# Moving the attention's first counts, its line of destination scores and its guard into the program of layer 3

## The chip, the cores and the metric

The kernel runs on one core of one Trainium2 chip. Its time is the device time of one execution in microseconds (us), of which the median over several runs is told. A core has five engines with programs of their own: TensorE (PE; its weight loads are shown as PEld), VectorE (DVE), ScalarE (ACT), GpSimd (POOL) and SyncE (SP), and 16 DMA engines that serve the queues of SP, ScalarE and GpSimd. Engines meet at semaphores only.

## The reference

A graph of 6250 nodes with 128 features and 106,250 edges (two directions of 50,000 random edges, and a loop at each node) goes through three message-passing layers and one graph attention, each of the two parts with a residual and a layer norm:

```
for l in range(3):
    m = concat([x[src], x[dst], edge_attr]) @ Wm[l].T + bm[l]
    x = leaky_relu(segment_sum(m, dst), 0.01)
x1 = layernorm(x_in + leaky_relu(x, 0.01))
h = x1 @ W;  a_src = h @ att_src;  a_dst = h @ att_dst
e = leaky_relu(a_src[src] + a_dst[dst], 0.2)
alpha = softmax of e over the edges of each dst
out = layernorm(x1 + segment_sum(alpha * h[src], dst) + bias)
```

## The kernel before

Nodes are padded to 6272, which are NB = 49 blocks of P = 128. A matrix of edge counts between blocks lies in HBM (`counts`), and sums over edges are matmuls with it: it is read in pieces of PH = 7 source blocks (128 partitions) by ND = 3 destination blocks, 672 KB each, PC = 7 pieces to a quad. A quad is GQ = 4 destination blocks; the first block of a quad is not dense but summed from gathered edge rows (GT = 18 tiles). There are NQA = 13 quads, number 0 to 12; quad 12 is the last and has two blocks only (47 and 48). Layers 2 and 3 are one program (`l == 1`, line 984) that goes through NQ2 = 26 turns Q, 13 for each layer. In turn Q, TensorE does the count matmuls of quad Q (`group`), with the steps for the nodes of quad Q-1 in between (`node_step`).

For layer 3 those steps are a relay of engines. ScalarE takes the sums out of PSUM (`take`, L1098 and L1099); TensorE does the linear matmuls (`linear`, L1457 to L1459); ScalarE copies them to `feat` (L1107); VectorE does the nonlinearity (L1284, L1298); TensorE turns the rows (L1467); VectorE adds the residual (L1303), which has come by a DMA from x (L1105, issued by ScalarE once the stores of the quad before have landed, `last_stored`), and normalizes (L1307 to L1317); TensorE turns back (L1476), ScalarE copies (L1121), TensorE multiplies by W (L1485), ScalarE copies (L1124) and VectorE forms both scores of each node (L1323, L1326), after which ScalarE issues the store of `table_h` (L1126). A last step weighs the rows for the attention: ScalarE takes two exponentials (`exponentials`, L1078 and L1079), VectorE multiplies (`weigh`, L1357 to L1368), ScalarE rounds to 16 bits (`high`, L1085), VectorE forms the rest (L1372), and SP stores the result (`keep_weighted`, L1175). For quad q this last step is run beside the relay of quad q+1: in VectorE's program `weigh(q)` stands ahead of `node_steps` of the next quad, in ScalarE's `high` stands behind the copy to `feat`.

A program ends with a meeting of all engines (lines 984, 1575, 1793 in the trace). After layers 2 and 3 come three that do nothing on this data (each engine reads a flag and skips them), then a small one, the guard (L1811 to L1846): TensorE turns the destination scores `a_dst` to one line, ScalarE copies it, SP stores it to HBM, waits for the landing (L1811) and reads it back into all partitions as `row` (L1815, two broadcasts). At the same time VectorE finds the largest and smallest source score and decides whether the short form of the attention may be used (`short`). The last program is the attention. Each engine first reads `short`. For each piece of counts, SP reads it (L1945, four buffers), ScalarE makes a step for each of its seven blocks from `row` (L2174), VectorE splits the counts by it into two masks (L2010, L2013), and TensorE multiplies both with the weighted rows (L2125); GpSimd gathers weighted rows of edges (L1961), which are summed at L2146. Each quad ends with a normalization and a store.

The order on each engine is the order in which the program is written. A DMA is issued by the engine that names it, and that engine goes on once it is issued; a wait ahead of it holds everything that follows on the same engine.

## Time and profile before

| | us |
|---|---|
| median of 3 runs (1718.11 to 1721.16) | 1718.4 |
| profiled execution | 1712.24 |
| its span | 1710.5 |
| last layer-3 count matmuls | near 1181 |
| first matmul of the attention | 1232.83 |

The profile is of one execution. Times in its rows count from the start of the span. "Busy" is the time in which an engine works; the idle time shown in brackets ahead of an instruction is put down to what ended it.

### The profile page before, as it was taken

The numbers are of one execution on the slowest core, as the hardware profiler recorded it, in microseconds if no ns is written. First come the engines' busy times: TensorE is split into PE (matmuls) and PEld (weight loads), VectorE is DVE, ScalarE is ACT, GpSimd is POOL, SyncE is SP. The second block draws the span as 40 slices with busy tenths as digits, with TensorE's granted clock in tenths as the row PEclk, the third lists the DMA queues.
The fourth block names the chain that finished last, engine by engine and source line by source line (L and its number), as shares of the span: only waits on it lengthen the run. The fifth ranks groups of instructions, "written<-read, shape, count | busy, mean of one in ns | idle before, by whom it ended". The sixth has DMA issues, their size and how long they took to land. (4 is left out here: it accounts for less than half of the span.)

```text
span 1710.5 us, 30400 instructions
## 1 busy us (share of the span) xinstructions
PE 1481.8 (87%) x11516; PEld 1107.6 (65%) x11516; DVE 1167.9 (68%) x2470; ACT 849.3 (50%) x1747; POOL 1069.1 (62%) x970
## 2 busy tenths in 40 slices
PE   5387888988887999999898999996299999999995
PEld 4266677776775555555554655654188888888884
DVE  7798999999996311111123455455389999999996
ACT  3355666566665200000002222223388888888885
POOL 6378788887881477777647767762425566545650
PEclk9689999999898999999898999997599999999998
DMA  4356766766765988888697999983656677666661
GB/s 156 114 205 213 257 237 241 250 239 217 254 228 195 358 270 275 274 265 282 193 287 217 280 285 299 277 254 103 229 179 197 206 225 218 210 202 200 211 195 45
DMA packets 209308, 386.66 MB, mean 226 GB/s; under 512 B 22105, under 2 KB 179751, under 8 KB 204032
## 3 DMA queue, kind: packets, MB, share of 16 engines
q1 hardware_dynamic: 136868, 258.16, 45.7%
q0 software_dynamic: 39584, 107.06, 20.4%
q10 hardware_dynamic: 32700, 19.37, 3.7%
q8 instruction: 95, 1.56, 0.4%
q14 instruction: 61, 0.50, 0.1%
HBM read 299.21 MB, written 85.29 MB: 225 GB/s over the span
## 5 line engine op out<-in xcount | busy, mean ns | idle before, releaser
L1041 POOL DMA_INDIRECT shared<-rows_hi_lo,edge_pairs x432 | 426.8, 988 | 219.8 <-issue 119.2
L2125 PE MATMUL bank<-weighted,shared 128*128 128x258 f16 x2352 | 393.9, 273 | 0.0
L2125 PE MATMUL wide<-weighted,shared 128*128 128x258 f16 x1274 | 335.1, 274 | 30.3 <-DVE shared L2010 25.7
L2174 ACT ACTIVATE att_steps<-feat,steep_src 128x384 bf16<-128x384 f32 (+1 forms) x637 | 326.8, 590 | 55.5 <-DVE shared L2010 48.0
L1961 POOL DMA_INDIRECT acc<-weighted_rows,edge_pairs x188 | 217.9, 1159 | 213.5 <-PE wide L2146 116.0
L903 ACT CAST count_stage<-wide 128x784 f16<-128x784 f32 x296 | 238.5, 812 | 148.2 <-PE wide L828 143.6
L2125 PEld LDWEIGHTS bank<-weighted,shared 128*128 128x128 f16 x2352 | 229.8, 98 | 30.4
L867 PE MATMUL bank<-zs,count_stage 128*128 128x256 f16 x1813 | 246.9, 279 | 0.3 <-PE bank L845 0.3
L828 PE MATMUL wide<-shared 128*128 128x196 f16 x1184 | 159.0, 261 | 68.8 <-DVE shared L737 66.4
L867 PEld LDWEIGHTS bank<-zs,count_stage 128*128 128x128 f16 x1813 | 178.4, 100 | 24.3 <-issue 0.5
L1534 PE MATMUL wide<-l_piece,weighted 128*128 128x384 f16 (+1 forms) x1092 | 185.5, 325 | 6.2 <-DMA l_piece<-counts 3.1
L1534 PE MATMUL wide<-l_piece,acc 128*128 128x384 f16 (+1 forms) x1092 | 185.5, 324 | 0.0
L687 POOL DMA_INDIRECT shared<-rows_hi_lo,edge_pairs x120 | 151.6, 1264 | 36.6 <-issue 34.1
L828 PEld LDWEIGHTS wide<-shared 128*128 128x128 f16 x1184 | 106.3, 101 | 102.1 <-DVE shared L737 95.8
L2125 PEld LDWEIGHTS wide<-weighted,shared 128*128 128x128 f16 x1274 | 123.0, 98 | 54.2 <-DVE shared L2010 28.1
L2010 DVE TENSOR_TENSOR shared<-shared,att_steps 128x1536 f16<-128x1536 f16 (+3 forms) x182 | 148.4, 816 | 13.3 <-PE bank L2125 12.2
L2013 DVE TENSOR_TENSOR shared<-shared 128x1536 f16<-128x1536 f16 (+3 forms) x182 | 149.9, 823 | 6.3
L1534 PEld LDWEIGHTS wide<-l_piece,weighted 128*128 128x128 f16 x1092 | 103.9, 100 | 75.4 <-issue 13.4
L1534 PEld LDWEIGHTS wide<-l_piece,acc 128*128 128x128 f16 x1092 | 104.2, 100 | 71.6 <-issue 15.8
L735 DVE TENSOR_TENSOR shared<-edge_keys,iota_pairs 128x1568 f16<-128x1568 f16 x148 | 143.2, 968 | 0.0
L737 DVE TENSOR_TENSOR shared<-edge_keys,iota_pairs 128x1024 f16<-128x1024 f16 x148 | 101.2, 684 | 0.0
L1107 ACT COPY feat<-wide 128x512 f32<-128x512 f32 (+2 forms) x26 | 14.6, 560 | 167.2 <-PE wide L1459 119.1
(299 smaller groups left out, 2077.4 us busy)
## 6 DMA issues: line engine op xcount, KB each, us to landing
l_piece<-counts SPq DMA_DIRECT2D x144, 672.0 KB, 5.1
shared<-counts SPq DMA_DIRECT2D x108, 672.0 KB, 4.4
counts<-count_stage SPq DMA_DIRECT2D x37, 1568.0 KB
shared<-rows_hi_lo,edge_pairs POOLq DMA_INDIRECT x552
weighted_rows<-weighted SPq DMA_DIRECT2D x11, 518.0 KB, 8.1
rows_hi_lo<-zs SPq DMA_DIRECT2D x7, 448.0 KB, 3.0
rows_hi_lo<-weighted SPq DMA_DIRECT2D x7, 448.0 KB, 6.2
acc<-weighted_rows,edge_pairs POOLq DMA_INDIRECT x188, 4.0
```

Source lines behind the costliest of these rows:

```text
L687: pool.indirect_dma_start(edge_row(g, t), None, ztab[0], bass.IndirectOffsetOnAxis(ap=gpairs[:, LG[g], t, 0:1].bitcast(U32), axis=0)).then ...
L735: nc.vector.tensor_tensor(cols[:, v, :, :, :], key[:, 0, :, :].unsqueeze(2).to_broadcast([P, BG // 2, CW, 2]), iota2[:].unsqueeze(1).to_br ...
L828: mm = nc.tensor.matmul(wide[n % 2][:, g * 256:g * 256 + CW], lows[:, b % NV, m // 2, :, m % 2], cols[:, b % NV, m // 2, :, m % 2], start= ...
L867: mm = nc.tensor.matmul(got[:, 0:2 * D], stage[:, d % NS, b * P:(b + 1) * P], zs[:, b, :, :].rearrange("p k f -> p (k f)"), start=(b == 0) ...
L903: nc.scalar.copy(to[:, u, :, :, :], wide[u % 2][:].rearrange("p (g n) -> p g n", g=UG)[:, :, 0:CW].rearrange("p g (b w) -> p g b w", w=GW) ...
L1041: pool.indirect_dma_start(rows16[:, t, :], None, ztab[k], bass.IndirectOffsetOnAxis(ap=gpairs[:, j, t, 0:1].bitcast(U32), axis=0)).then_in ...
L1534: mm = nc.tensor.matmul(bank[v][:, d0 * P:z * P], halves[k][:, b, part, :], piece_of(c)[:, 0:z - d0, h * P:(h + 1) * P], start=(b == 0 and ...
L1961: pool.indirect_dma_start(edge_row(i).bitcast(I32), None, wtab, bass.IndirectOffsetOnAxis(ap=gpairs[:, j, t, 0:1].bitcast(U32), axis=0)).t ...
L2010: nc.vector.tensor_tensor(pos, p_in, steps[:, s % NV, 0:n, 0:hn, :].rearrange("p s b n -> p s (b n)"), ALU.min).then_inc(pos_ready, 1)
L2013: nc.vector.tensor_tensor(masks[:, s % NV, 1, 0:n, 0:hn, :].rearrange("p s b n -> p s (b n)"), p_in, pos, ALU.subtract).then_inc(rest_read ...
L2125: mm = nc.tensor.matmul(bank[2 * (d + 1) + kind][:, 0:2 * HE], masks[:, s % NV, kind, d, h, :], wh[:, b, kind * 2 * HE:(kind + 1) * 2 * HE ...
L2174: st = nc.scalar.activation(steps[:, s % NV, 0:n, h, :], row_q, ACT.Relu, bias=steep_src[:, b:b + 1], scale=STEEP)
```

## The change

Nothing of what is computed changes. Moved into the program of layers 2 and 3 are the first four reads of the attention's counts, the turning, storing and broadcasting of the destination scores, now in two parts (blocks 0 to 46 as soon as quad 11 has its scores, blocks 47 and 48 at the end), and the whole guard, whose own program goes. The attention's buffers for these pieces, its `row` and the guard's small tiles use room in `shared`, `feat` and `dst`, which is free by then. For the last quad the order is another: the `table_h` store of quad 11 is issued after ScalarE has taken the sums of quad 12; the x rows of quad 12 are read by SP, not by ScalarE; VectorE forms x times degree of quad 12 ahead of the scores of quad 11; and the weighing of quad 11 is cut in two, `weigh_high` between normalization and scores of quad 12 and `weigh_low` behind them. The exponentials wait for `hw_ready` (the products are there) instead of `low_ready`. The scaled rows of quad 12 are kept in other tiles. Indentation is cut by twelve blanks; lines that only moved to a new scope are left out.

```diff
@@ -428,6 +428,7 @@
         nc.vector.memset(top_ref[:], 0.0)
+        nc.vector.memset(short[:].bitcast(F32), 0.0)
@@ -961,6 +962,21 @@
         scale_of = {1: unit, 2: unit2}
+        NS = 4
+        n_piece = NS * ND * PH * P
+        room16 = shared[:].bitcast(F16)
+        att_piece = room16[:, 0:n_piece].rearrange("p (c s n) -> p c s n", c=NS, s=ND)
+        att_got = [sem(f"att_piece_got{c}") for c in range(NS)]
+        across, line_ready, line_out, row_in, rest_in = (sem("a_dst_in_psum"), sem("line_ready"), sem("line_stored"), sem("row_in"),
+                                             sem("row_rest_in"))
+        guard_step, guard_turned = sem("guard_step"), sem("guard_in_psum")
+        line_dram = nc.dram_tensor("a_dst_line", [NB, P], F32).ap()
+        row = feat
+        B_END = GQ * NJ - 1
+        W_END = NB - B_END
+        a_lines = [dst[0:B_END, 0:P], dst[0:W_END, P:2 * P]]
+        neg_src, ends = dst[:, 2 * P:2 * P + NB], dst[:, 3 * P:3 * P + 2]
+        range2, inside = dst[0:1, 3 * P + 4:3 * P + 6], dst[0:1, 3 * P + 8:3 * P + 10]
@@ -1024,6 +1040,13 @@
+    def scaled_rows(q, kind):
...
+        _, _, _, w = of_quad(q)
+        if q == NQA - 1:
+            return (x_deg, y_lin)[kind][:, QP * P // 2:QP * P // 2 + w.stop]
+        return (lead, hb)[kind][:, w]
@@ -1074,16 +1097,29 @@
                     if q:
-                        act.wait_ge(low_ready, 2 * q)
+                        act.wait_ge(hw_ready, 2 * q)
...
                 def high(q, kind):
-                    _, _, _, w = of_quad(q)
...
                     nc.scalar.copy(half(blocks.start, blocks.stop, kind, 0),
-                                   (lead, hb)[kind][:, w].rearrange("p (k f) -> p k f", f=D)).then_inc(high_ready, 1)
+                                   scaled_rows(q, kind).rearrange("p (k f) -> p k f", f=D)).then_inc(high_ready, 1)
...
+                def keep_h(q):
...
+                    a, z, _, _ = of_quad(q)
+                    blocks = quad_blocks(q)
+                    act.wait_ge(hc, 3 * q + 2)
+                    act.dma_start(table_h[blocks.start * P:blocks.stop * P, :].rearrange("(k p) f -> p k f", p=P),
+                                  hrow[:, a:z, :]).then_inc(last_stored, 16)
...
+                def keep_line(part):
...
+                    n = a_lines[part].shape[0]
+                    act.wait_ge(across, part + 1)
+                    nc.scalar.copy(a_lines[part], bank[1][0:n, part * P:(part + 1) * P]).then_inc(line_ready, 1)
@@ -1097,9 +1133,11 @@
                     nc.scalar.activation(sums[v][:, d], bank[v][:, d], ACT.Copy, scale=scale_of[k][:, 3:4]).then_inc(taken, 1)
+                    if k == 2 and q == NQA - 1:
+                        keep_h(q - 1)
...
                         exponentials(q - 1)
-                    if k == 2:
+                    if k == 2 and q < NQA - 1:
@@ -1112,7 +1150,9 @@
                         return
-                    if q:
+                    if q == NQA - 1:
+                        keep_line(0)
+                    elif q:
@@ -1122,12 +1162,16 @@
                     nc.scalar.copy(hrow[:, a:z, 0:D], bank[6][:, w].rearrange("p (k f) -> p k f", f=D)).then_inc(h_ready, 1)
-                    act.wait_ge(hc, 3 * q + 2)
-                    act.dma_start(table_h[rows, :].rearrange("(k p) f -> p k f", p=P), hrow[:, a:z, :]).then_inc(last_stored, 16)
+                    if q < NQA - 2:
+                        keep_h(q)
...
                     take(Q)
+                high(NQA - 2, 0)
+                high(NQA - 2, 1)
+                keep_h(NQA - 1)
                 exponentials(NQA - 1)
+                keep_line(1)
@@ -1188,8 +1232,30 @@
                         keep_weighted(Q - 3 - NQA)
-                for q in range(NQA - 3, NQA):
-                    keep_weighted(q)
+                keep_weighted(NQA - 3)
+                a, z, _, _ = of_quad(NQA - 1)
+                end = quad_blocks(NQA - 1)
+                sp.wait_ge(last_stored, 32 * (NQA - 1))
+                sp.dma_start(resid[:, a:z, :], x[end.start * P:end.stop * P, :].rearrange("(k p) f -> p k f", p=P)).then_inc(res_got, 16)
+                sp.wait_ge(deg_ps, NQ2)
+                sp.wait_ge(y_ps, NQ2 - 1)
+                for c in range(NS):
+                    sp.dma_start(att_piece[:, c, :, :], counts.rearrange("s l n -> l s n")[
+                        :, 0:ND, c * PH * P:(c + 1) * PH * P]).then_inc(att_got[c], 16)
+                line_all = line_dram.rearrange("(a b) p -> a (b p)", a=1)
+                sp.wait_ge(line_ready, 1)
+                sp.wait_ge(y_done, NQA - 1)
+                sp.dma_start(line_dram[0:B_END, :], a_lines[0]).then_inc(line_out, 16)
+                sp.wait_ge(line_out, 16)
+                sp.dma_start(row[:, 0:ND * P], line_all[:, 0:ND * P].partition_broadcast(P)).then_inc(row_in, 16)
+                sp.dma_start(row[:, ND * P:B_END * P], line_all[:, ND * P:B_END * P].partition_broadcast(P)).then_inc(rest_in, 16)
+                keep_weighted(NQA - 2)
+                keep_weighted(NQA - 1)
+                sp.wait_ge(line_ready, 2)
+                sp.wait_ge(y_done, NQA)
+                sp.dma_start(line_dram[B_END:NB, :], a_lines[1]).then_inc(line_out, 16)
+                sp.wait_ge(line_out, 32)
+                sp.dma_start(row[:, B_END * P:NP], line_all[:, B_END * P:NP].partition_broadcast(P)).then_inc(rest_in, 16)
@@ -1317,11 +1383,16 @@
                     nm.then_inc(x1_ready, 1)
+                    if q == NQA - 1:
+                        weigh_high(q - 1)
+                    if q == NQA - 2:
+                        first_step(Q + 1)
+                    unused = lead if q == NQA - 2 else x1t
...
                         nc.vector.tensor_tensor_reduce(
-                            out=x1t[:, i * P:(i + 1) * P], in0=hrow[:, i, 0:D], in1=att_row[:, 0, :], scale=1.0, scalar=0.0,
+                            out=unused[:, i * P:(i + 1) * P], in0=hrow[:, i, 0:D], in1=att_row[:, 0, :], scale=1.0, scalar=0.0,
@@ -1334,7 +1405,7 @@
                     nc.vector.tensor_scalar(wh_src[:, blocks], hrow[:, a:z, D], STEEP, None, ALU.mult)
-                    nc.vector.tensor_tensor(hb[:, w].rearrange("p (k f) -> p k f", f=D), hrow[:, a:z, 0:D],
+                    nc.vector.tensor_tensor(scaled_rows(q, 1).rearrange("p (k f) -> p k f", f=D), hrow[:, a:z, 0:D],
@@ -1349,16 +1420,36 @@
-                def weigh(q):
...
-                    a, z, _, w = of_quad(q)
+                def guard_link(n, ins):
+                    ins.then_inc(guard_step, 1)
+                    dve.wait_ge(guard_step, n)
...
+                def src_ends():
...
+                    guard_link(1, nc.vector.tensor_scalar(neg_src, a_src[:], -1.0, None, ALU.mult))
+                    nc.vector.tensor_reduce(ends[:, 0:1], a_src[:], AX.X, ALU.max)
+                    nc.vector.tensor_reduce(ends[:, 1:2], neg_src, AX.X, ALU.max).then_inc(guard_step, 1)
...
+                def guard():
...
+                    dve.wait_ge(guard_turned, 1)
+                    guard_link(3, nc.vector.tensor_reduce(range2, bank[0][0:1, 0:2 * P].rearrange("p (k n) -> p k n", k=2),
+                                                          AX.X, ALU.max))
+                    nc.vector.tensor_scalar(inside[:, 0:1], range2[:, 0:1], top_ref[0:1, 0:1], UP, ALU.subtract, ALU.is_le)
+                    guard_link(4, nc.vector.tensor_scalar(inside[:, 1:2], range2[:, 1:2], top_ref[0:1, 0:1], DOWN, ALU.add, ALU.is_le))
+                    guard_link(5, nc.vector.tensor_tensor(inside[:, 0:1], inside[:, 0:1], inside[:, 1:2], ALU.mult))
+                    nc.vector.tensor_tensor(short[:], inside[:, 0:1], fast[:], ALU.mult)
...
+                def weigh_high(q):
...
+                    a, z, _, _ = of_quad(q)
...
                     dve.wait_ge(link, 5 + 3 * q + 2)
-                    rows = hb[:, w].rearrange("p (k f) -> p k f", f=D)
-                    nc.vector.tensor_tensor(lead[:, w].rearrange("p (k f) -> p k f", f=D), rows,
+                    rows = scaled_rows(q, 1).rearrange("p (k f) -> p k f", f=D)
+                    nc.vector.tensor_tensor(scaled_rows(q, 0).rearrange("p (k f) -> p k f", f=D), rows,
@@ -1367,10 +1458,14 @@
+                def weigh_low(q):
...
+                    blocks = quad_blocks(q)
...
                         nc.vector.tensor_tensor(half(blocks.start, blocks.stop, kind, 1),
-                                                (lead, hb)[kind][:, w].rearrange("p (k f) -> p k f", f=D),
+                                                scaled_rows(q, kind).rearrange("p (k f) -> p k f", f=D),
@@ -1378,13 +1473,18 @@
                         bounds()
-                    if Q:
+                    if 0 < Q < NQ2:
                         first_step(Q - 1)
-                    if Q - 2 >= NQA:
-                        weigh(Q - 2 - NQA)
+                    if NQA <= Q - 2 < NQ2 - 2:
+                        weigh_high(Q - 2 - NQA)
+                        weigh_low(Q - 2 - NQA)
...
                         node_steps(Q - 1)
-                weigh(NQA - 1)
+                src_ends()
+                weigh_low(NQA - 2)
+                guard()
+                weigh_high(NQA - 1)
+                weigh_low(NQA - 1)
@@ -1547,8 +1647,29 @@
                     group(Q)
+                def turn_a_dst(part):
...
+                    pe.wait_ge(operand_ready, NQA + part)
+                    pe.wait_ge(taken, NQ2 - 1)
+                    if part:
+                        pe.wait_ge(line_ready, 1)
+                    b, n = part * B_END, a_lines[part].shape[0]
+                    nc.tensor.transpose(bank[1][0:n, part * P:(part + 1) * P], a_dst[:, b:b + n], ident[:]).then_inc(across, 1)
...
+                def turn_ends():
...
+                    pe.wait_ge(guard_step, 2)
+                    pe.wait_ge(taken, NQ2)
+                    for i in range(2):
+                        tr = nc.tensor.transpose(bank[0][0:1, i * P:(i + 1) * P], ends[:, i:i + 1], ident[:])
+                    tr.then_inc(guard_turned, 1)
...
                     node_step(c, NQ2 - 1)
+                    if c == 1:
+                        turn_a_dst(0)
+                turn_a_dst(1)
+                turn_ends()
@@ -1790,62 +1911,6 @@
...
-            def _(sp):
-                sp.wait_ge(line_ready, 1)
-                sp.dma_start(line_dram, a_line[:]).then_inc(line_out, 16)
-                sp.wait_ge(line_out, 16)
...
-                link(nc.vector.tensor_tensor(short[:], inside[:, 0:1], fast[:], ALU.mult))
@@ -1944,10 +2006,14 @@
-                    for g in range(NQA * PC):
+                    for g in range(NS, NQA * PC):
                         read(g)
...
-                    sp.sem_inc(s_tick, 1)
+                    with sp.If(way(sp)):
+                        sp.wait_ge(row_in, 16)
+                        sp.wait_ge(rest_in, 32)
+                        for c in range(NS):
+                            sp.wait_ge(got[c], 16)
@@ -2216,7 +2282,7 @@
                 if q == 0 and m == NM:
-                    act.wait_ge(rest_in, 16)
+                    act.wait_ge(rest_in, 32)
@@ -2238,8 +2304,7 @@
     with act.Else():
-        act.wait_ge(row_in, 16)
-        act.wait_ge(rest_in, 16)
+        act.sem_inc(s_tick, 1)
```

## Rows read from the trace of the kernel before

**Rows 1.** The page, part 1: busy time, share of the span, instructions, by engine.
```profile
PE 1481.8 (87%) x11516; PEld 1107.6 (65%) x11516; DVE 1167.9 (68%) x2470; ACT 849.3 (50%) x1747; POOL 1069.1 (62%) x970
```

**Rows 2.** Chain of waits, 1180 to 1234 us: start us, length us, what.
```profile
1215.10 16.11 DMA shared<-counts
```

**Rows 3.** Timeline, end of layer 3: start us, length us, engine, line, output<-input [idle before <-releaser].
```profile
1182.10 0.58 ACT L1124 COPY l_hrow<-bank 128x512 f32<-128x512 f32 x1 [1.37 <-PE bank L1485]
...
1184.54 0.38 ACTq L1126 DMA_DIRECT2D table_h<-l_hrow  x1
...
1186.35 1.19 PE L1457 MATMUL wide<-dst,w 128*128 128x256 f32 x2 [4.08 <-ACT dst L1099]
...
1187.33 0.39 ACTq L1105 DMA_DIRECT2D shared<-in_x  x1
...
1189.88 0.37 ACT L1107 COPY feat<-wide 128x256 f32<-128x256 f32 x1 [2.62 <-PE wide L1459]
...
1192.01 0.42 DVE L1284 SCALAR_TENSOR_TENSOR shared<-wide,feat 128x256 f32<-128x256 f32 x1
...
1198.94 0.29 DVE L1323 CUSTOM_DVE_ANT_0 shared<-l_hrow,att_row 128x128 f32<-128x128 f32 x1 [2.87 <-ACT l_hrow L1124]
...
1204.08 0.36 SPq L1175 DMA_DIRECT2D weighted_rows<-weighted  x1
```

**Rows 4.** Timeline from the guard's program to the first attention matmul, and line 1793's border.
```profile
1210.04 1.28 ACT L1820 ACT_TABLE_LOAD   x1 [6.51 <-PEq L1575]
...
1211.62 0.33 SPq L1811 DMA_DIRECT2D a_dst_line<-a_dst_line_sb  x1
...
1213.05 0.82 SPq L1815 DMA_DIRECT2D feat<-a_dst_line  x2
...
1214.88 0.39 ACTq L2165 DMA_DIRECT2D att_resid<-x_rows  x1
...
1215.56 0.94 POOL L1961 DMA_INDIRECT acc<-weighted_rows,edge_pairs  x1 [44.79 <-issue]
...
1218.57 5.67 ACT L2174 ACTIVATE att_steps<-feat,steep_src 128x384 bf16<-128x384 f32 x11 [6.98 <-DMA feat<-a_dst_line]
...
1232.83 0.40 PE L2125 MATMUL wide<-weighted,shared 128*128 128x258 f16 x1 [21.65 <-DVE shared L2010]
...
L1793 SPq EVENT_SEMAPHORE  x1: 17/17/17, 1214.2 to 1214.2; - x1
```

**Rows 5.** Windows: stretch, length, busy us by engine, granted clock, DMA share, GB/s.
```profile
552.00:562.00 10.00, 9.21 (x41) 4.90 (x42) 9.83 (x15) 9.98 (x7) 0.00 (x0) 0.70 1.05 384
...
1190.00:1200.00 10.00, 2.60 (x8) 1.51 (x8) 5.00 (x22) 3.61 (x7) 0.00 (x0) 0.50 0.20 66
...
1213.00:1218.00 5.00, 0.00 (x0) 0.00 (x0) 0.85 (x5) 0.00 (x0) 1.88 (x2) 0.50 0.82 185
...
1218.00:1225.00 7.00, 0.00 (x0) 0.00 (x0) 0.00 (x0) 5.84 (x12) 5.43 (x6) 0.50 0.95 398
...
1260.00:1300.00 40.00, 39.63 (x360) 34.69 (x358) 36.56 (x69) 35.59 (x78) 13.49 (x12) 1.00 0.58 178
```

**Rows 6.** DMA issues of 1140 to 1260 us: KB each, median us to landing.
```profile
feat<-a_dst_line SPq DMA_DIRECT2D x1, 2944.0 KB, 13.2
...
weighted_rows<-weighted SPq DMA_DIRECT2D x3, 518.0 KB, 4.2
...
weighted_rows<-weighted SPq DMA_DIRECT2D x1, 259.0 KB, 3.0
...
shared<-in_x ACTq DMA_DIRECT2D x1, 128.0 KB, 2.1
```

**Rows 7.** Lines L1161 (547 to 552 us) and L1945: durations ns, landing us, minimum/median/maximum.
```profile
DMA to landing us min/median/max: 4.2/4.2/4.2
...
L1945 SPq DMA_DIRECT2D shared<-counts x91: 320/360/7282, 1215.1 to 1682.4; - x91
...
DMA to landing us min/median/max: 2.4/4.4/21.4
```

More of the change, by code:

```diff
@@ L1869, in build @@
             NQA = NJ + 1
-            n_piece, n_mask, n_hot = NS * ND * PH * P, NV * 2 * ND * MB * P, EDGE_TILES * P
+            n_mask, n_hot = NV * 2 * ND * MB * P, EDGE_TILES * P
             n_acc = 2 * NP // WR
-            room16 = shared[:].bitcast(F16)
-            piece = room16[:, 0:n_piece].rearrange("p (c s n) -> p c s n", c=NS, s=ND)
+            piece, got = att_piece, att_got
             at = n_piece
@@ L1911, in build @@
                 sm("edge_first_taken"))
-            got = [sm(f"piece_got{c}") for c in range(NS)]
             edge_got = [[edge_got[c], sm(f"edge_rows_got{c}")] for c in range(NEP)]
```

45 lines of the change are left out of this document (removed).

## Prediction

> **What bounds the kernel now.** I read the page's busy shares first. TensorE is busy for 87% of the span [rows 1], so what counts is where it is not. The windows show it at 39.63 of 40.00 us inside the attention [rows 5], so there the time is set by matmuls, and every microsecond by which the first attention matmul starts earlier should arrive at the end. Then I read the chain of waits from 1180 us on: its largest piece before that first matmul is 16.11 us of waiting for a piece of `counts` [rows 2]. Last I read the timeline around the border between layer 3 and attention. Layer 3's last quad (two blocks) is a relay between VectorE, TensorE and ScalarE; its last event is the SP store at 1204.08 [rows 3]. The guard's own program starts at 1210.04, the attention's first instruction is at 1214.88 and its first matmul at 1232.83 [rows 4]. Meanwhile the DMA engines carry 66 GB/s at 1190 to 1200 us [rows 5], and from 1213.05 on SP's queue gets everything at once: two broadcasts of the destination scores, then four pieces of counts. The large broadcast lands 13.2 us after its issue [rows 6], the first piece only after it. So between 1204 and 1233 the kernel waits for transfers that could have run in the idle stretch before.
>
> **The transfers moved into layer 3, on SP's queue.** SP gets, in this order: x rows of the last quad, four pieces of counts, the line of scores (47 blocks), its two broadcasts, two weighted stores, the line's last two blocks, a wait for their landing, a last small broadcast. SP cannot leave the layer's program before this last wait is over. I expect this to set the new border.
> 1. The x load waits until the `table_h` store of the quad before has landed. That store is issued at 1184.54 in both kernels, as it waits for VectorE's sums; ScalarE's x load behind the same count goes out at 1187.33 [rows 3]. The load costs 0.39 us of issue, so the first piece goes out at 1187.8. The waits on degrees and on y are over by then (in order on TensorE ahead of the linear matmuls at 1186.35).
> 2. Seven such pieces issued alone at 548 us land the first 4.2 us after issue [rows 7], and the stretch behind runs at 384 GB/s [rows 5]; three more of 688 KB at that rate are 5.4 us. Four pieces are in at 1197.4; I allow 1 us for spread over the 16 engines: 1198.4.
> 3. The line's store lies behind them in the same queue. Alone it takes 1.43 us from its issue to SP's next (1211.62 to 1213.05) [rows 4]; behind pieces its start-up is hidden, so I add nothing, with 1.4 as the other end. The broadcasts go out at 1198.4 and 1198.8.
> 4. The large one took 13.2 us [rows 6], with the gathers of GpSimd beside it from 1215.56 [rows 4]. They do not run now. Together the broadcasts are 3.08 MB; at the 384 GB/s of an undisturbed queue plus 2.1 us to start that is 10.1 us from 1198.4. Landing thus lies between 1208.5 and 1212.0; I take the middle, 1210.3.
> 5. The two weighted stores (518 and 259 KB) and the line's rest lie behind. If the queue stays full they are 0.8 MB, 2.1 us, and about 0.6 us for the last landing; alone they took 4.2, 3.0 [rows 6] and 1.4 us. I take the full queue: landing at 1213.0, last broadcast issued at 1213.4. That is SP's exit.
>
> At step 3 a rule of the Trainium skill speaks against the change. The trace shows a 49-row store whose issue-to-use time is 1.43 us [rows 4]. "DMA: Bandwidth & Descriptors", section "Why a DMA increments its semaphore by 16 and not by 1", says that a copy issued from SP or ScalarE uses the largest number of engines up to 16 that divides its outer dimension. 49 rows would then run on seven engines, 47 rows on one. I have no row for one engine; an estimate from the page alone would put the line about 1 us later. The sum stands without it.
>
> **Does the relay still matter?** Its new order, from the timeline's own gaps:
> - ScalarE no longer waits for VectorE's sums before it takes the last sums out of PSUM: it is free at 1182.7, after L1124 [rows 3], instead of 1184.9. VectorE forms x*degree before its sums. The linear matmuls start near 1183.4 instead of 1186.35 [rows 3] and end by 1187.0 at the low clock.
> - ScalarE meanwhile issues the store (1184.9) and does the Exp pair with its table load (to about 1186.6), so the copy to `feat` is at 1187.1 instead of 1189.88. VectorE follows at 1187.5 instead of 1192.01, as the eight-block weighting before it is gone from there: 4.5 us.
> - From there to L1303 1.66 us as before: 1189.2. But the x load, issued at 1187.4 and 2.1 us long [rows 6], lands at 1189.5. From 1193.67 to the first sum at 1198.94 are 5.27 us: 1194.8. The weighting of the quad before (2.0 us: L1357 at 1187.29 to L1368's end at 1189.25) lies in VectorE's wait of 2.87 us there [rows 3]; if that cover is gone it costs what sticks out.
> - Sums to score arguments 2.1 us: 1196.9. Then VectorE has the range of the sources (0.7), the low halves (1.3), the guard (1.2, five tiny instructions), and the last weighting (2.1): end near 1202.2, last store 1202.6, against 1204.08. The guard's transposes and the copies of the line (0.4 and 0.3 us each) lie in TensorE's and ScalarE's waits; their output has to be ready for SP only after the broadcast, ten microseconds later.
> So the relay ends about 2 us earlier, and nobody profits: SP's exit at 1213.4 is later by 11. `last_stored` at ScalarE's end shares the engines with the broadcast, but has ten microseconds of room. The added memset, and waiting for `hw_ready` instead of `low_ready` before Exp (both long met), cost 0.1 us at most.
>
> **From SP's exit to the first matmul.** Before: last issue ended at 1204.44, next working program at 1210.04: 5.6 us through the borders of the programs in between [rows 3, 4]. These stay. The guard's program, from 1210.04 to the border L1793 at 1214.2, goes [rows 4]. From a border to ScalarE's first issue at 1214.88 some 0.65 us stay: 1213.4 + 5.6 + 0.65 = 1219.65. Then 0.39 issue; a table load of 1.28, which so far sits at L1820 in the program that goes [rows 4]: without it the Relu steps have none ahead, so I expect it here (other end: 0). Four step activations at 5.67/11 = 0.515 us are 2.06, VectorE's mask 1.02, gaps 0.12. First matmul at 1224.5 instead of 1232.83: **8.3 us earlier**. Pieces and scores are all there, so VectorE and ScalarE run ahead of TensorE from then on. GpSimd's gathers now start about 4 us before the first matmul instead of 17.3 us [rows 4]; they are first needed near 49 us after it (the chain's first L2146 at 1282.00), and 18 of them take some 25 us: nothing.
>
> Sum: profiled execution 1712.24 (span 1710.5 and 1.74 around it) less 8.3 gives 1703.9. The runs shown have a median of 1718.4, 6.2 above that execution; the difference carries over: 1718.4 - 8.3 = 1710.1.
>
> The second rule weighed is on the table load. The trace shows one of 1.28 us ahead of a plain Copy at L1820 and none ahead of the Relu steps at 1218.57 [rows 4]. "ScalarE: Activation LUTs", section "Table sets: the hidden batching unit", says that cheap functions such as Relu and Copy are in every set. By that the steps need no load, and the first matmul would be at 1223.2, the Exp load coming later under the matmuls.
>
> **Rivals.**
> - *The queue does not hold SP.* If later transfers overtake or the bandwidth is far higher, the relay ends the layer: last store 1202.6, the line's rest 1.4, exit 1204.4, first matmul 1215.5: 17.3 us gained, 1701.1. For it: ScalarE's stores on the other queue land in 3 us in this stretch. Against: pieces issued at 1215.10 to 1217 land up to 21.4 us after issue [rows 7], as things do that wait in line behind a broadcast.
> - *The exit comes later, and the gain shrinks under what can be told.* Broadcast 13.2 as measured, 1 to 2 us of spread more and stores at 4.2 and 3.0: exit near 1218.5 to 1220, gain 2 to 3, about 1715.5 to 1717.
> - *Slower: SP's queue runs dry between transfers.* One issue at L1945 takes up to 7282 ns [rows 7], so SP is blocked while a broadcast is under way. If it can only put the stores in when the broadcast is done, and the broadcasts run at the 185 GB/s of 1213 to 1218 [rows 5], they last 2.1 + 16.6 from 1198.4, to 1217.1; then 4.2, 3.0 and 1.4 one after another and 0.4 of issue: exit 1226.1. That is beyond 1221.7, the exit from which this kernel is no faster: first matmul 1237.2, 4.4 slower, 1722.8. Against: at 1218 to 1225 the same broadcast ran with 398 GB/s beside gathers [rows 5].
> - *It does not do what it says:* the data come early, but the first matmul waits for something else, above all steps or gathers. ScalarE makes steps for 0.515 us each, seven per piece (3.6 us), against 4.6 us of matmuls per piece: against it. Its time would be in the second rival's.
>
> **How the numbers follow.** Forecast (gain 5 to 11.5) 0.60; no hold by the queue 0.13; shrunken gain or one that does not arrive (under 5) 0.19; slower mechanism 0.08. I predict 1710. Its own range: exit 1210.5 to 1216.5 gives 1707 to 1713.5. For 8 in 10 I reach to 1700.5 (first rival) and to 1717 (second). A measurement of this kernel can tell 0.2%, 3.4 us, from no change. Under that lies most of the second rival's part: same 0.14, faster 0.78, slower 0.08.
>
> **What would show it.** In the trace after: four pieces issued within 1187 to 1190; broadcasts about 11 us later; DMA share near 1 from 1189 to 1212; SP's last issue near 1213 as the last thing before the border while VectorE ends near 1202; the first mask a step after ScalarE's first four activations, with no wait for a DMA. The forecast is wrong if SP's last issue is before 1208 or after 1219, if the time from it to the first matmul is not near 11 us, or if TensorE then waits inside the attention.

## The result, and the profile after

The kernel after takes 1711.6 us (median of 11 runs, 1708.0 to 1717.4); the kernel before, run beside it, 1721.2 us (median of 11, 1715.5 to 1724.5). The ratio is 0.995 (95% interval 0.9936 to 0.9963): 8.6 us, 0.5%, faster (the two medians themselves are 9.5 us apart). Forecast were 8.3 us less and 1710.

The busy times of the engines, in the order of [rows 1], are what they were:

```profile
PE 1484.0 (87%) x11517; PEld 1112.6 (65%) x11517; DVE 1167.0 (68%) x2471; ACT 848.5 (50%) x1748; POOL 1075.2 (63%) x970
```

The two profiled executions differ by 2.7 us only (spans 1710.5 and 1707.8), not by 8.6. The profiled execution of before, 1712.24, was quicker than every one of the eleven above, so the spans say little about the change, and the stretch has to be measured from an event that both kernels reach in the same way. I use the `table_h` store of quad 11 as zero: 1184.54 before [rows 3], 1190.17 after. Two of the edits, ScalarE's order and VectorE's x times degree, stand ahead of it, but it comes 4.39 us behind the `x_rows` store of the same quad in both kernels. In the timeline of ScalarE, before:

```profile
1180.15 0.38 ACTq L1122 DMA_DIRECT2D x_rows<-shared  x1
```

and after:

```profile
1185.78 0.38 ACTq L1162 DMA_DIRECT2D x_rows<-shared  x1
1190.17 0.38 ACTq L1115 DMA_DIRECT2D table_h<-l_hrow  x1
```

So the 5.63 us by which the zero is later in this execution of after arose further ahead; over the profiled executions of all kernels in this study it lies anywhere from 1184.5 to 1196.1. From that store to the first attention matmul (the **stretch** below) it was 48.29 us and is 39.88: 8.41 less. From that matmul to the end of the span it is 477.67 us before and 477.72 after, so nothing is given back.

The timeline of SP's queue of the kernel after, at the end of layer 3 (start us, length us, engine, line, output<-input):

```profile
1193.04 0.37 SPq L1239 DMA_DIRECT2D shared<-in_x  x1
1193.53 2.21 SPq L1243 DMA_DIRECT2D shared<-counts  x4
1195.85 0.34 SPq L1248 DMA_DIRECT2D a_dst_line<-dst  x1
1204.73 0.35 SPq L1250 DMA_DIRECT2D feat<-a_dst_line  x1
1205.13 0.43 SPq L1251 DMA_DIRECT2D feat<-a_dst_line  x1
1205.60 2.11 SPq L1219 DMA_DIRECT2D weighted_rows<-weighted  x2
1207.81 0.34 SPq L1256 DMA_DIRECT2D a_dst_line<-dst  x1
1218.77 0.34 SPq L1258 DMA_DIRECT2D feat<-a_dst_line  x1
```

SP's issues have two holes: 8.5 us between the line's store and the first broadcast, and 10.6 us between the store of the line's last two blocks and the last small broadcast. The waits of SP's queue in the same stretch name both (engine, line, what it waited for: total us, times, longest):

```profile
SPq L1258 <- DMA a_dst_line<-dst: 10.6, 1, 10.6
SPq L1250 <- DMA a_dst_line<-dst: 8.5, 1, 8.5
```

Both are waits for small stores (23.5 and 1 KB), and most of each is time in which the store lies in the queue behind something large (the first kept 1.5 us of its own, see kernel 6). The windows show it (columns as in [rows 5]); 66 GB/s at the end of the relay before became:

```profile
1186.00:1195.50 9.50, 5.36 (x32) 2.98 (x29) 4.58 (x28) 4.75 (x10) 0.00 (x0) 0.73 0.30 79
1195.50:1204.00 8.50, 2.87 (x9) 1.39 (x9) 6.86 (x35) 3.80 (x9) 0.00 (x0) 0.50 0.96 346
1204.00:1206.50 2.50, 0.00 (x0) 0.00 (x0) 2.33 (x12) 0.45 (x2) 0.00 (x0) 0.50 0.20 50
1206.50:1216.50 10.00, 0.00 (x0) 0.00 (x0) 0.81 (x3) 0.29 (x1) 0.00 (x0) 0.50 0.99 359
1216.50:1219.00 2.50, 0.00 (x0) 0.00 (x0) 0.00 (x0) 0.00 (x0) 0.00 (x0) 0.50 0.27 79
```

The DMA engines are full with the pieces, have a hole of 2.5 us around 1205 (50 GB/s), and are full again with the large broadcast. No compute engine is busy from 1207.3 on. The DMA issues from 1190 to 1222 us (columns of [rows 6]) give the landings:

```profile
feat<-a_dst_line SPq DMA_DIRECT2D x1, 2816.0 KB, 11.1
shared<-counts SPq DMA_DIRECT2D x4, 672.0 KB, 6.2
weighted_rows<-weighted SPq DMA_DIRECT2D x1, 518.0 KB, 12.3
```

The chain of waits (start us, length us, what) then runs through the border of the programs into the attention:

```profile
1224.46 0.28 ACTq L1919
...
1225.07 0.40 ACTq L2231
...
1225.50 1.28 ACT L2240
...
1226.80 2.14 ACT att_steps L2240 x4
...
1229.03 0.97 DVE shared L2076
...
1230.05 0.39 PE wide L2191
```

No DMA stands in it where [rows 2] had 16.11 us of one. What stands ahead of it is SP's exit from the layer's program, 1219.11.

### The profile page after: what moved, and what is told of

It is laid out like the page before. It is cut to its first block and busy times, and to the rows that moved or that the text cites. A ratio compares the mean times of both kernels' runs of the same rounds, so it can differ in the third digit from the quotient of the medians.

```text
span 1707.8 us, 30399 instructions
## 1 busy us (share of the span) xinstructions
PE 1484.0 (87%) x11517; PEld 1112.6 (65%) x11517; DVE 1167.0 (68%) x2471; ACT 848.5 (50%) x1748; POOL 1075.2 (63%) x970
## 5 line engine op out<-in xcount | busy, mean ns | idle before, releaser
L868 PE MATMUL bank<-zs,count_stage 128*128 128x256 f16 x1813 | 250.7, 281 | 0.3 <-PE bank L846 0.3
L1145 ACT COPY feat<-wide 128x512 f32<-128x512 f32 (+2 forms) x26 | 14.6, 560 | 168.4 <-PE wide L1559 116.1
```

The source lines that it names most:

```text
L868: mm = nc.tensor.matmul(got[:, 0:2 * D], stage[:, d % NS, b * P:(b + 1) * P], zs[:, b, :, :].rearrange("p k f -> p (k f)"), start=(b == 0) ...
```

## The experiments

Each kernel is the kernel after with the edit shown. "Exit" is the end of SP's last issue in layer 3's program and "border" the time from there to ScalarE's first issue of the attention; all are counted from quad 11's `table_h` store. In the kernel after: exit 28.94, border 5.96, stretch 39.88.

| kernel | exit | border | stretch | ratio to before (95%) |
|---|---|---|---|---|
| before | 19.90 | - | 48.29 | 1 |
| after | 28.94 | 5.96 | 39.88 | 0.995 (0.9936-0.9963) |
| 1 SP's last wait in the attention | 17.77 | 6.87 | 29.62 | 0.9885 (0.9852-0.9917) |
| 2 no early counts | 20.42 | 5.96 | 32.77 | 0.9913 (0.9888-0.9939) |
| 3 old order of the relay | 27.21 | 6.45 | 38.65 | 0.9931 (0.9909-0.9952) |
| 4 guard in its own program | 27.88 | 8.60 | 41.47 | 0.9973 (0.9952-0.9994) |
| 5 = 1 and 3 | 21.12 | 12.75 | 38.89 | 0.9957 (0.9939-0.9976) |
| 6 line's store of 48 rows | 26.99 | 5.95 | 37.93 | 0.9944 (0.9921-0.9967) |
| 7 = 1 and 2 | 17.57 | 8.00 | 35.33 | 0.9931 (0.9909-0.9954) |
| 8 = 1 and 6, x load later | 17.82 | - | 29.21 | 0.9899 (0.9873-0.9925) |
| 9 = 5, ScalarE's wait too | 21.55 | 6.50 | 33.05 | 0.9936 (0.9916-0.9955) |
| 10 = 8, ScalarE's wait too | 17.61 | - | 29.01 | 0.9899 (0.9881-0.9917) |
| 11 = 1 again | 17.62 | 7.07 | 29.67 | 0.9904 (0.9883-0.9926) |

(In "before" the guard's program with its broadcasts stands behind this exit, and SP's last issue in it ends at 29.33, so no border is given. In 8 and 10 ScalarE's first issue comes after its first steps, so it marks no border.) The ratios have intervals 5 to 11 us wide, so the sizes of single edits are read from the stretch, and the ratio only says whether they arrive. One kernel only was profiled twice (1 and 11: 29.62 and 29.67), and its broadcast went out at 14.51 and 14.05 us; I read nothing into differences under 1 us in the stretch.

**1. SP's last wait later.** The wait for the line's last two blocks and the last small broadcast go from the end of the layer's program to the head of the attention's SP program.

```diff
-                            sp.wait_ge(line_out, 32)
-                            sp.dma_start(row[:, B_END * P:NP], ...).then_inc(rest_in, 16)
 # attention, SP, first thing in either branch
+                        sp.wait_ge(line_out, 32)
+                        sp.dma_start(row[:, B_END * P:NP], ...).then_inc(rest_in, 16)
```

> The kernel after, but SP's wait for the landing of the line's last two blocks and the last small broadcast stand at the head of the attention's SP program, not at the end of layer 3's. Measured by one stretch: from the issue of quad 11's table_h store to the first attention matmul; before 48.3 us, after 39.9 us. Theory Q (SP's exit from layer 3 is set by the transfers in line on its own queue): SP leaves once the line's last store is issued, 11.0 us earlier; the first counts and scores are there by then, so the stretch is 28.9 us and the ratio to the kernel before near 0.9887. Rival R (the transfers themselves are needed and their bandwidth sets the start): the first mask then waits for counts or scores, the stretch stays at 36 us or more, ratio 0.993 or more.

Exit 17.77, stretch 29.62 (28.9 expected; the border was 0.9 us longer), ratio 0.9885. Eleven microseconds of exit became ten of stretch and about as much of time. SP's wait behind the broadcast set the end of the layer, and it was not needed there: ScalarE waits for those scores only ahead of the steps of the second quad, which begin 23.6 us behind the first matmul (1243.43 in this kernel). Rows of its timeline of SP's queue:

```profile
1207.54 0.46 SPq L1256 DMA_DIRECT2D a_dst_line<-dst  x1
1218.84 0.35 SPq L2003 DMA_DIRECT2D feat<-a_dst_line  x1
```

The same 11 us pass between them as in the kernel after, but the border now lies inside: ScalarE issued its first transfer of the attention at 1214.86. The second execution of this kernel (11) gave 29.67.

**2. No early counts.** The four pieces are issued by the attention's own SP program, as before the change; the line and its broadcasts stay in layer 3.

```diff
-                            for c in range(NS):
-                                sp.dma_start(att_piece[:, c, :, :], counts...).then_inc(att_got[c], 16)
 # attention, SP
-                    for g in range(NS, NQA * PC):
+                    for g in range(NQA * PC):
```

> The kernel after without the four early reads of counts; they are issued in the attention's program, as before. The scores' broadcasts and the guard stay early. Theory Q: the four pieces only lengthened the line on SP's queue; the broadcasts go out some 9 us earlier, SP leaves near 8 us earlier, the first piece then lands 4.2 us after its issue; stretch 33.0 us (6.9 less than after), ratio near 0.991. Rival C (the early counts are what the gain came from): SP's exit stays or the wait for the first piece comes back in full, stretch 41.5 to 48 us, ratio 0.996 to 1.0.

Stretch 32.77, as expected: without the half of the change that gives it its name, the kernel gains 7.1 us more. The pieces cost 8.5 us of exit by standing ahead of the line (the broadcast went out at 6.0 instead of 14.6), and returned 1.4 us as cover (from ScalarE's first issue to the first matmul 6.39 instead of 4.98 us). In its chain of waits the DMA is back, but is short, as it has no broadcast ahead of it:

```profile
1218.67 4.79 DMA shared<-counts
```

**3. The old order of the relay.**

```diff
                                 if q == NQA - 1:
-                                    keep_line(0)
-                                elif q:
-                                    high(q - 1, 0)
-                                    high(q - 1, 1)
+                                ...   # high() ahead of keep_line(), for every quad; keep_h, weighting and sums likewise
```

> The kernel after with the order of before for the last quad: table_h store of quad 11 and its rounding in their old places on ScalarE, weighing of quad 11 whole and ahead of the node steps, x*degree in its old place; the x rows are still read by SP. Theory Q: the relay ends 3 us later, near 1204 of 1219 in the time of the trace after, and SP leaves as before this edit; stretch 39.9 us within 0.5, ratio as the kernel after (0.995). Rival O (the order of the chain gave the gain or a part): stretch about 43 us, ratio near 0.997.

The relay ended 3.0 us later (the last weighted store at 20.20 instead of 17.17), and the stretch was 38.65, not longer than in the kernel after. As expected, the new order is worth nothing here. That it came 1.2 us shorter was not expected. Its broadcast went out at 13.53 instead of 14.56, as in the two other kernels with the old order (13.66 and 13.56). Quad 12's rows and `table_h` stores, 260 KB on ScalarE's queue, leave later there (the latter at 14.84 instead of 11.38) and no longer lie beside the pieces; that this is the reason is argued and was not tested.

**4. The guard back in its own program.**

```diff
 # VectorE and TensorE of layer 3
-                            src_ends()
-                            guard()
-                            turn_ends()
 # a program of its own behind layer 3, with the same three functions
+            block = c3.enter_context(nc.Block())
```

> The kernel after with the guard back in a program of its own behind the programs of the layers (TensorE's two transposes, VectorE's range and five small instructions); the line of scores and the counts stay early. Theory Q: this program costs what it took VectorE before plus its border, 1210.04 to 1212.43 and 0.6: 3.0 us, stretch 42.9 us, ratio near 0.9968. Rival (the guard lay beside something longer and its move was worth nothing): stretch 39.9 us. Rival (the whole gain came from the guard's program going, 4.2 us and more): stretch 46 to 48 us.

Border 8.60 instead of 5.96: the guard's program costs 2.64 us (3.0 expected) when it contains no transfers. The stretch of 41.47 lies 1.4 under the 42.9 expected, as the exit too was 1.06 us earlier. In the timeline there (columns of [rows 3]) the guard's first and last instruction of VectorE stand, and the attention's first issue behind them:

```profile
1225.37 0.19 DVE L1904 TENSOR_SCALAR dst<-a_src 128x49 f32<-128x49 f32 x1 [17.80 <-PEq L1665]
...
1227.57 0.15 DVE L1916 TENSOR_TENSOR short<-dst,fast 1x1 int32<-1x1 f32 x1
1228.58 0.40 ACTq L2237 DMA_DIRECT2D att_resid<-x_rows  x1
```

**5. Edits 1 and 3 together.** With SP's wait out of the way, the relay should set the exit, and its order should be worth its 3 us.

> The kernel of the run with the late wait (SP's last wait and small broadcast in the attention's program), and in it the last quad's order of before. Theory Q: with the line on SP's queue out of the way, the relay is what ends layer 3, so its order now counts: SP's last weighted store went out 3.0 us later with the old order than with the new, and the stretch from quad 11's table_h store to the first attention matmul grows from 29.6 to 32.6 us. Rival N (the new order is worth nothing in either place): 29.6 us, the same ratio as the run with the late wait (0.9885).

SP's exit was where expected (21.12), but the stretch was 38.89 instead of 32.6: the border took 12.75 us. SP had left at 1217.17, no compute engine was busy, and the windows of this kernel show what still ran:

```profile
1217.50:1223.80 6.30, 0.00 (x0) 0.00 (x0) 0.00 (x0) 0.00 (x0) 0.00 (x0) 0.50 0.84 306
1223.80:1229.90 6.10, 0.00 (x0) 0.00 (x0) 0.00 (x0) 0.00 (x0) 0.00 (x0) 0.50 0.03 9
```

The transfers ran until about 1223.8, and a border of 6.1 us later, at 1229.93, ScalarE issued. ScalarE ends layer 3 with a wait for all its stores. Its last one, quad 12's `table_h` rows, was issued at 1211.01, 3.9 us later by the old order and just behind the broadcasts, the first of which went out at 1209.72:

```profile
1209.72 0.35 SPq L1244 DMA_DIRECT2D feat<-a_dst_line  x1
...
1211.01 0.38 ACTq L1115 DMA_DIRECT2D table_h<-l_hrow  x1
```

In kernel 1 that store left at 1201.28, ahead of the broadcast of 1204.73, and landed after 3.9 us. Its landing in kernel 5 is not in the trace; that ScalarE waited for it is inferred from the time at which the transfers ended. I had written in the prediction that this store "has ten microseconds of room"; so it had, as long as SP waited ten microseconds longer. Kernel 9 tests this.

**6. The line's first store with 48 rows** instead of 47 (the 48th is stored again later).

```diff
-                            sp.dma_start(line_dram[0:B_END, :], a_lines[0]).then_inc(line_out, 16)
+                            sp.dma_start(line_dram[0:B_END + 1, :], dst[0:B_END + 1, 0:P]).then_inc(line_out, 16)
```

> The kernel after, but the first store of the line takes 48 rows, not 47 (one row more, which the second store writes again, and nothing reads in between). By the Trainium skill, DMA: Bandwidth & Descriptors, 47 rows go through one engine and 48 through sixteen. Rule K: the time from the landing of the last early piece to SP's first broadcast falls from the 1.5 us of the trace after to 0.5 us or less, and SP's exit comes 1 us earlier; the stretch is 38.9 us instead of 39.9, the ratio not to be told from the kernel after's. Rival: the split does not matter, 1.5 us stay.

The broadcast went out at 13.05 instead of 14.56, 0.2 us behind the last piece's landing instead of 1.5. The exit came 1.95 us and the stretch 1.95 us earlier, where 1 was expected. The DMA view of the kernel after for 1203 to 1206 us, in 40 slices, shows why:

```profile
GB/s 302 232 140 84 63 27 20 20 21 20 20 20 27 20 20 20 20 27 14 21 28 21 21 7 0 0 0 0 0 0 0 0 0 0 0 0 102 82 164 143
```

When the pieces are in, some 20 GB/s remain for 1.2 us: 24 KB, the size of the line's store (23.5), at about 1/19 of the 384 GB/s of a full stretch. That is near what one engine of sixteen would carry (24 GB/s, an estimate from the 384). The same view of this kernel, 1197.4 to 1200.4 us, stays near 300 or above until its last 0.4 us and has no such tail:

```profile
GB/s 382 382 406 335 382 430 358 406 358 406 358 382 382 406 358 406 358 382 382 382 382 382 324 403 365 355 301 342 342 315 350 344 331 340 328 296 275 247 190 127
```

This agrees with the rule of the Trainium skill that I weighed and left out of the sum ("DMA: Bandwidth & Descriptors", "Why a DMA increments its semaphore by 16 and not by 1": 47 rows go to one engine, 48 to sixteen). The size is less certain than this pair: over the executions with the new relay the broadcast went out at 14.56, 14.51, 14.19 and 14.05 with 47 rows, and at 13.05, 13.23 and 14.01 with 48, 0.9 us earlier on average. The last of these, kernel 10, still had about half a microsecond at 20 GB/s, and in kernel 11 the last piece itself landed late, only 0.2 us ahead of the broadcast. That the tail belongs to the 47 rows is borne out by kernels 4 (47 rows, the tail is there) and 8 (48 rows, none); how much of the broadcast's time it costs stays open.

**7. Edits 1 and 2 together.** Kernels 1 and 2 each gain; do they add up?

> The kernel of the run with the late wait, and without the early reads of counts. Theory Q: SP's exit is set by the relay in both, so the early counts neither hold nor hurt there; but the first piece now is issued at the attention's start and lands 4.2 us later, while ScalarE's load and first four steps take until 4.0 us: 6.2 to 6.4 us from the attention's first ScalarE instruction to the first matmul instead of 5.0. Stretch 30.8 us against 29.6; ratio 0.989. Rival C (the early counts are where the gain comes from): stretch 40 us or more.

They don't: 35.33 us, against 30.8 expected and 29.62 with the early counts. The exit was as expected (17.57). Two things were not. The border was 8.00: transfers ran until about 1212.2, 2.1 us after SP's exit at 1210.10, so ScalarE's wait for its stores is again the likely one that held it; this was not tested. And the pieces were issued at 1218.53, behind the last small broadcast and beside the x rows on ScalarE's queue, and the first mask came at about 1226.8: 9.8 us from ScalarE's first issue to the matmul, which is 4.8 more than with pieces in place. VectorE's wait for them, from the view of waits (columns as above):

```profile
DVE shared L2059 <- DMA shared<-counts: 7.1, 1, 7.1
```

and the two issues, from the timeline of SP's queue:

```profile
1218.14 0.35 SPq L2000 DMA_DIRECT2D feat<-a_dst_line  x1
1218.53 16.36 SPq L2006 DMA_DIRECT2D shared<-counts  x6
```

So the early counts are worth 5.7 us against this kernel, where SP doesn't have to wait behind them, and cost 7.1 us when it does (kernel 2). My expectation had taken the cover's worth from the second case. Not all of the 5.7 us need be the price of late counts: the first piece landed 7.8 us after its issue here and 4.79 us after it in kernel 2, and what stood just ahead of it in the queue here alone is the small broadcast. A kernel that issues the pieces ahead of that broadcast was not run; if they landed in 4.8 us then, an estimate from these two kernels, some 3 of the 5.7 us would go.

**8. Edits 1 and 6 together, and ScalarE's x load behind its first step groups.**

> The kernel of the run with the late wait, with 48 rows in the line's first store, and with ScalarE's read of x1 rows behind its first three step groups, not ahead of them. Expected best. Theory Q: the exit is set by the relay, so 48 rows give nothing; the read was 0.4 us of issue ahead of the first step: stretch 29.2 us against 29.6, ratio 0.988, not to be told from the run with the late wait. Rival R (the transfers set it still): 48 rows take another 1 us off, 28.2 us.

29.21, as expected. The exit (17.82) is that of the relay in kernel 1, so an earlier broadcast brings nothing.

**9. Kernel 5 with ScalarE's last wait moved as well.** VectorE takes over the one hazard that it guarded in the attention.

```diff
 # layer 3, ScalarE
-                            act.wait_ge(last_stored, 32 * NQA)
 # attention, ScalarE, behind load(0) and the first step groups; in the other branch first
+                    act.wait_ge(last_stored, 32 * NQA)
 # attention, VectorE, ahead of the second half of the first mask
+                        if s == 0:
+                            dve.wait_ge(last_stored, 32 * NQA)
```

> The old order of the relay with SP's last wait moved as before, and now ScalarE's last wait too (for the stores of rows of x1 and of table_h): it stands in the attention behind ScalarE's first steps, and VectorE waits for the same count ahead of the second half of its first mask. Theory W (the size missed by the kernel with only SP's wait moved, 38.9 us instead of 32.6, was ScalarE's wait for the last quad's table_h store, which landed 27.7 us after quad 11's store while SP had left at 21.1): SP's exit stays near 21.1 us after quad 11's store, ScalarE's first issue of the attention comes 6 to 6.9 us later, at 27.1 to 28.0, and the first attention matmul at 32.1 to 33.0; ratio 0.991. Rival V (the border itself is long, 12.7 us, for another reason, such as code that is still to be loaded): 38 to 39 us again, ratio near 0.995. The difference to the new order with the wait moved (29.6) is then what the order of the relay is worth once nothing else holds the border: 3 us by W.

Border 6.50 instead of 12.75, stretch 33.05 instead of 38.89. ScalarE's wait for its stores had held the border. The timelines of both queues show the border (SP's last store of layer 3, ScalarE's first issue of the attention):

```profile
1211.14 0.35 SPq L1249 DMA_DIRECT2D a_dst_line<-dst  x1
...
1217.99 0.42 ACTq L2225 DMA_DIRECT2D att_resid<-x_rows  x1
```

Against kernels 1 and 11 (29.6 and 29.7), which keep ScalarE's wait, the new order of the relay is worth 3.4 us here; kernel 10, which moves it too, is 4.0 us quicker than this one, with two further edits in it. What it is worth thus depends on which wait is left: nothing with SP's wait in place (kernel 3), 9.3 us with ScalarE's alone (kernel 5 against 1, as the store then leaves ahead of the broadcasts), 3.4 to 4.0 us with neither.

**10. Kernel 8 with ScalarE's wait moved, and 11, kernel 1 again,** on one chip.

> The version with the line's store of 48 rows, SP's last wait moved and the x load issued later (29.2 us from quad 11's store to the first attention matmul), with ScalarE's last wait moved too. Theory W: with the new order ScalarE's store is issued some 3 us earlier, and its wait did not set the border, so nothing is left to gain by moving it: 28.7 to 29.6 us, ratio 0.989 as before. Rival: the wait still held the border a little (one of the kernels with this order had 6.9 us between SP's exit and ScalarE's first issue where another had 6.0): 28.0 to 28.6 us.

> The kernel with only SP's last wait moved, a second time, on the chip of the one above, to compare the two. Stretch from quad 11's store to the first attention matmul again 29.0 to 30.2 us, ratio 0.988 to 0.990. If the version with the other three edits is better by more than 0.6 us in the stretch, they are worth keeping; by W they are worth nothing here, as the relay sets the exit and the 48 rows and the moved wait take effect off that path.

29.01 and 29.67 us, 1698.5 and 1700.8 us (medians of 6 runs each, intervals 0.9881 to 0.9917 and 0.9883 to 0.9926). The three further edits shorten the stretch by 0.66 us, just over the 0.6 that I had set as worth keeping, and 0.4 of it is what the late x load was expected to give. But it is one profile against one (kernel 8, with two of the three, had 29.21), and the intervals of the times overlap, so I don't count it as a gain. The simplest version that beats both kernels of the case is kernel 1, one wait and one issue moved: some 18 us under the kernel before in the two series that timed it, and about 10 under the kernel after in the stretch.

## Why the prediction was right, and where it was not

The mechanism (SP's exit, held by a wait in its own queue, plus an unchanged border) held, and was shown by kernels 1 and 2. Its steps, with the 5.63 us taken off the times after:

1. *x load at 1187.4, first piece at 1187.8:* 1187.41 and 1187.90.
2. *Pieces in by 1198.4, of which 1 us was an allowance for spread:* the last landed at 1197.6, which is the sum without it (1197.4) and 0.2.
3. *The line's store, nothing added, 1.4 as the other end:* here the step failed. The broadcast went out at 1199.1, 1.5 us after the last piece. The other end of that step, 1.4, was right. It did not show in the total because step 2's allowance, for a spread that didn't come, was 0.8 too long. 0.7 remained.
4. *Landing at 1210.3:* 1210.6. The large broadcast took 11.1 us from its issue, where it had been 13.2 [rows 6]. So it was shorter, as the sum had it; whether the missing gathers are the reason is not shown, as the pieces of counts behind it are missing too.
5. *Stores and the line's rest on a full queue, exit 1213.4:* the last wait ended and the exit came at 1213.14 to 1213.48. The wait ended 2.5 us behind the broadcast's landing, where the sum had 2.7. The queue was not full in that window, as I had taken it (79 GB/s), but little was left in it.
6. *The relay:* linear matmuls at 1183.3 (1183.4), copy to `feat` 1186.5 (1187.1), VectorE 1186.9 (1187.5), first sum 1194.95 (1194.8), end 1201.7 (1202.2). The three groups of linear matmuls took 0.70, 0.70 and 1.07 us instead of the 1.2 each of the low clock that I had expected. The stretch of 1186.00 to 1195.50 above was granted 0.73 on average, so it ran in part at the 2.4 GHz level. "The relay ends about 2 us earlier, and nobody profits" held in this kernel (3). That it would be the next bound once SP is free is what kernel 9 adds.
7. *Border 5.6 and 0.65:* 5.96 against 6.25. The guard's program, which I gave 4.2 us with its transfers, costs 2.64 without them.
8. *Issue to first matmul 4.87, with a table load:* 4.98, and the load is there (1225.50). The Trainium skill says that cheap functions such as Relu are in every set ("ScalarE: Activation LUTs", "Table sets: the hidden batching unit"), and from that I had worked out a time without the load. The row has one of 1.28 us ahead of the Relu steps, and the row decides. Why it stands there, no run here shows.

First matmul 1224.42 against 1224.5. That close a hit is luck in part: steps 2, 3, 6 and 7 erred by 0.3 to 1.5 us with both signs.

Of the rivals, "the queue does not hold SP" is refuted by the 10.6 us wait; "it runs dry" had a grain of truth in the hole of 2.5 us around 1205, which came from the line's store and the broadcast's own start (0 GB/s from about 1204.8 to 1205.7 in the view shown with kernel 6) and not from issue blocking: the stores were issued in 2.11 us while the broadcast ran. "The exit comes later" fails on the exit of 1213.48, and "it does not do what it says" on a first mask that waits for ScalarE's steps and for no DMA. What the prediction did not see is that the early counts, the core of the change, work against it: it put the line behind their full transfer time, which the runs show as 8.5 us of exit (28.94 against 20.42), and never asked what the exit would be without them. It also called ScalarE's closing wait harmless on the strength of a room that SP's wait alone made.

## What to carry over

A wait at the end of one program holds every engine at the border. Before a transfer is put early into a queue, ask what small, awaited transfer lies behind it in that queue, and move that wait to where its data is first used; here this was worth 10 us, more than the whole change. The worth of data fetched early has no fixed sign: here it was +5.7 us with the wait moved (part of it perhaps the small broadcast ahead of the late pieces, kernel 7) and -7.1 us without. And when one closing wait is moved, look for the next on every other engine (kernels 5 and 9).

## What the runs showed of the hardware that I had not expected

- A 23.5 KB store of 47 rows ran at 20 GB/s, where the full set of engines moved 384; with 48 rows the tail was gone in kernel 6 and short in kernel 10.
- A 1 KB store landed 11 us after its issue (10.6 us of SP's wait) behind 2.8 MB in the same queue, and a 132 KB store on the other queue, issued 1.3 us behind the first broadcast, took up to 12.8 us (1211.01 to 1223.8 in kernel 5, by the end of the traffic). Issued ahead of the broadcasts in kernel 1 it landed after 3.9 us, and in kernel 2, 4.8 us behind the large one, after 8.0.
- The border itself was longer while transfers ran. Each engine reads the flag of the branch in it: 0.28 us in the kernel after (1224.46 in the chain above), when the DMA engines were idle; in kernels 1 and 11, with the broadcast under way, the chains of waits have

```profile
1213.48 1.06 ACTq L1917
```

in kernel 1, and

```profile
1215.21 1.25 ACTq L1917
```

in kernel 11, for the same read, which is most of the 0.9 and 1.1 us by which their border is longer than 5.96. The read is not the whole account: in kernel 8 it took 0.28 us at 265 GB/s, and ScalarE's first instruction of the attention (the table load) still came 6.85 us behind the exit.
